# A depthwise 3x3 convolution on TensorE: from diagonal 128x128 weights to four 128x32 column tiles fed through DRAM

## The chip, the cores and the metric

The kernel runs on one NeuronCore of one Trainium2 chip. The metric is the device time of one execution in microseconds (us). The kernel before takes 1090.34 us, the median of three runs (1087.66 to 1090.42).

## What is computed

The input `x` has 16 images of 128 channels and 28x28 pixels. Cut to what matters:

```
h = conv3x3(group_norm(x), dw_w, groups=128)        # depthwise: 9 taps per channel
h = prune(relu(bn1(h + dw_b)), 4.0)
h = prune(relu(bn2(conv1x1(h, pw_w) + pw_b)), .001)
x = x + h
t = tokens(x)                                        # 784 tokens of 128 per image
q, k, v = (layer_norm(t) @ W.T >= threshold)         # 0/1 spikes
t = t + (causal(q @ k.T) > 0.1) @ v
t = t + top2_of_8_experts(layer_norm(t))             # 128 -> 512 -> gelu -> 128
out = image(t)
```

The threshold after the convolution turns small errors into 0 or 1. The convolution is therefore computed with more than f16 precision: the normalised input and the weights are each split into a high and a low f16 half.

## The kernel before, in words

The images go through a pipeline of five stages. In step k, image k is normalised, image k-1 is convolved, image k-2 gets its residual, layer norm and projections, image k-3 its attention, and image k-4 its routing: its rows are sent to the experts' regions in DRAM by 14 indirect DMAs from POOL (L503). The steps run until about 560 us. Then come 105 tiles of expert work, and a last pass that gathers the outputs; the diff touches neither. The order of each engine's instructions is written out by hand (the `body(step)` functions) and the engines meet at semaphores.

What the diff touches, by engine:

- **ACT**, `group_norm`: L830 writes the normalised image `xn64`, scaled, in f32; L834 writes its high half to `padx`, a plane with a border of zeros (30x30 values per channel). **POOL**, L485: the low half, `xn64` minus the high half. `padx` holds two images, so L834 waits for the convolution of the image before the last (`conv_ready`).
- **PE**, `conv` (L549 to L565): a depthwise tap as a matmul with a diagonal 128x128 weight matrix. Per tap and per half image (392 pixels) there are three products: high weight by high input, high by low, low by high. That makes 9 x 2 x 3 = 54 matmuls of 392 columns, all accumulated in `pair_a` in PSUM. They are cut into pieces that fill PE's waits in the step: 3 matmuls after each of three pieces of the attention's `scores` (L632), 9 ahead of `attend` (L647), 24 behind it, and 12 between the transposes of the layer norm's rows (`turn_xn`, L587) and the `queries` (L592).
- **DVE**, `make_taps`: makes the 18 diagonal matrices once, at the start.
- **SP**, L329 to L348: per step the copy of the routing input into `t_all` (L340), a second load of `x` for the residual (L343), and the load of the image after next (L348), which waits for `xn_ready`.

Other names of the rows: L581 transposes the residual's result, L659 and L661 transpose the routing input and multiply it by the router's weights, and DVE L1086 takes the layer norm's statistics of both. L1154 adds the attention to the residual, L862 on ACT copies the transposed rows from PSUM to SBUF for the projections, and L1140 on DVE makes the spikes. `pair_a` to `pair_d` are PSUM buffers.

In this kernel all pieces of the convolution, and what follows, stand in one function on PE:

## Time and profile before

| | |
|---|---|
| median of three runs | 1090.34 us |
| the profiled execution | 1091.99 us |
| its span, first to last instruction | 1090.2 us |
| mean granted TensorE clock | 0.861 of full speed |
| PE busy | 801.6 us, 74% |
| DVE, ACT, POOL busy | 599.9, 469.9, 489.2 us |

The profiled execution took 1.65 us more than the median. Busy times overlap, so they don't add up to the span; what an edit is worth is read in its stage. A row of the timeline has its start, its duration, the engine, the line, the operation, output and inputs, how many instructions it stands for, and in brackets the idle time of the engine before it with the releaser.

### The profile page before, as it was taken

What the parts mean: (1) busy time and instruction counts of PE and PEld (TensorE: products, weight loads), DVE (VectorE), ACT (ScalarE), POOL (GpSimd) and SP (SyncE); (2) the same over time, 40 slices, a digit from 0 to 9 for tenths busy, and PEclk for the clock granted to TensorE, in tenths of its full rate; (3) what the DMA queues carried; (4) which work ended last, traced back from release to release, by engine and by line L of the source; (5) the groups of instructions that cost most, each with busy time, mean ns of one, the idle gap of its engine ahead of it and who ended that gap; (6) DMA issues with size and microseconds to landing.
All of it is one profiled execution on the core that took longest, in us unless ns stands there. A gap on an engine that the chain in (4) does not pass through costs nothing.

```text
span 1090.2 us, 20118 instructions
## 1 busy us (share of the span) xinstructions
PE 801.6 (74%) x6460; PEld 581.4 (53%) x6460; DVE 599.9 (55%) x1804; ACT 469.9 (43%) x922; POOL 489.2 (45%) x501
## 2 busy tenths in 40 slices
PE   0899687777887678776748857658888788888624
PEld 0456354444553345443527746547777687778523
DVE  4678576655675448545663724436445454445547
ACT  1265345342554235523335725525555565556300
POOL 4010554455544453545444465555455555555400
PEclk9999998888988888888667968869989999999755
DMA  8211121121212111111113323222343333333994
GB/s 245 49 56 49 31 66 65 64 70 36 67 63 66 47 53 58 54 58 31 54 42 85 66 57 60 62 57 69 85 90 78 65 75 76 65 75 75 250 300 161
DMA packets 123037, 86.52 MB, mean 79 GB/s; under 512 B 96483, under 2 KB 105191, under 8 KB 122946
## 3 DMA queue, kind: packets, MB, share of 16 engines
q1 hardware_dynamic: 106034, 52.86, 20.1%
q0 software_dynamic: 13888, 26.03, 8.2%
q10 hardware_dynamic: 3024, 6.43, 1.6%
q8 instruction: 56, 0.92, 0.4%
q14 instruction: 35, 0.29, 0.1%
HBM read 30.50 MB, written 35.48 MB: 61 GB/s over the span
## 4 chain that ended last, share of the span: by engine, by line
PE 46%; issue 17%; DVE 16%; another core or an unknown queue 10%; ACT 6%; DMA 3%; POOL 1%; DVEq 0%; SPq 0%; ACTq 0%; POOLq 0%
PE pair_d L767 11%; PE pair_a L561 11%; PE pair_c L750 5%; PE pair_b L750 5%; DMA out<-w 2%; DVE p_area L1140 2%; ACT xb_x L940 2%; DVE st L1086 2%; PE pair_c L592 2%; PE pair_b L581 2%; PE pair_d L632 2%; ACT seen_g L872 1%; DVE xb_x L1377 1%; ACT seen_g L933 1%
## 5 line engine op out<-in xcount | busy, mean ns | idle before, releaser
L513 POOL DMA_INDIRECT expert_rows<-conv_y,dest x210 | 213.5, 1017 | 201.8 <-DVE conv_y L1393 152.2
L561 PE MATMUL pair_a<-conv_y,p_area 128*128 128x392 f16 x864 | 202.7, 371 | 74.2 <-issue 73.8
L503 POOL DMA_INDIRECT dispatched_rows<-p_area,pos x224 | 212.7, 949 | 97.9 <-issue 66.3
L767 PE MATMUL pair_d<-w,xb_x 128*128 x2520 | 195.3, 230 | 29.0 <-issue 28.7
L767 PEld LDWEIGHTS pair_d<-w,xb_x 128*128 128x128 f16 x2520 | 169.3, 103 | 40.3 <-issue 35.2
L940 ACT ACTIVATE xb_x<-seen_g 128x512 f16<-128x512 f32 x210 | 120.7, 625 | 149.2 <-remote 121.0
L561 PEld LDWEIGHTS pair_a<-conv_y,p_area 128*128 128x128 f16 x864 | 87.4, 106 | 166.1 <-issue 126.2
L1393 DVE TENSOR_TENSOR conv_y<-pair_d,share 128x256 f32<-128x256 f32 x105 | 44.4, 423 | 202.3 <-remote 171.9
L1377 DVE TENSOR_TENSOR xb_x<-seen_g,xb_x 128x512 f16<-128x512 f32 x210 | 135.7, 688 | 27.8 <-ACT xb_x L940 22.6
L750 PE MATMUL pair_c<-xrt,w 128*128 128x256 f16 x624 | 92.2, 290 | 35.2 <-issue 35.1
L750 PE MATMUL pair_b<-xrt,w 128*128 128x256 f16 x636 | 89.3, 286 | 17.6 <-issue 15.4
L485 POOL TENSOR_TENSOR conv_y<-conv_y 128x784 f16<-128x784 f32 x16 | 26.2, 1638 | 152.9 <-ACT conv_y L834 152.9
L750 PEld LDWEIGHTS pair_c<-xrt,w 128*128 x624 | 61.5, 103 | 53.2 <-issue 45.5
L890 ACT ACTIVATE root<-var 128x15 f32<-128x15 f32 x20 | 4.3, 214 | 173.8 <-issue 141.1
L933 ACT ACTIVATE seen_g<-pair_b 128x512 f32<-128x512 f32 x106 | 58.5, 591 | 46.5 <-remote 40.0
L750 PEld LDWEIGHTS pair_b<-xrt,w 128*128 x636 | 62.2, 103 | 30.7 <-issue 22.4
L1086 DVE BATCH_NORM_STATS2 st<-pair_d 112x6 f32<-112x128 f32 x98 | 20.8, 284 | 94.8 <-remote 93.6
L492 POOL TENSOR_TENSOR p_area<-p_area 112x896 f16<-112x896 f32 x14 | 25.5, 1824 | 88.0 <-ACT p_area L878 88.0
L933 ACT ACTIVATE seen_g<-pair_c 128x512 f32<-128x512 f32 x104 | 56.6, 592 | 10.7 <-remote 8.2
L853 ACT ACTIVATE p_area<-pair_b,shift,rstd 112x128 f32<-112x128 f32 x112 | 40.9, 466 | 33.9 <-DVE shift L1115 16.0
L764 PE MATMUL pair_d<-b,two_rows 128*128 x210 | 48.3, 230 | 9.4 <-DVE xb_x L1377 5.3
L592 PE MATMUL pair_c<-p_area,w_t 128*128 128x272 f32 (+1 forms) x128 | 49.5, 510 | 6.7 <-DVE p_area L1140 3.6
(224 smaller groups left out, 1154.7 us busy)
## 6 DMA issues: line engine op xcount, KB each, us to landing
xb_x<-in_x SPq DMA_DIRECT2D x32, 392.0 KB, 3.6
p_area<-expert_rows SPq DMA_DIRECT2D x12, 784.0 KB
t_all<-p_area SPq DMA_DIRECT2D x16, 392.0 KB, 2.9
out<-w ACTq DMA_DIRECT2D x16, 392.0 KB, 2.7
t_all<-in_L_ffn_W SPq DMA_DIRECT2D x16, 256.0 KB, 6.2
dispatched_rows<-p_area,pos POOLq DMA_INDIRECT x224
expert_rows<-conv_y,dest POOLq DMA_INDIRECT x210
w<-expert_rows SPq DMA_DIRECT2D x4, 784.0 KB, 14.1
```

Source lines behind the costliest of these rows:

```text
L503: pool.indirect_dma_start(xs, bass.IndirectOffsetOnAxis(ap=pos[:, u, t, k:k + 1].bitcast(U32), axis=0), rows[:, u, t, :].bitcast(U32), Non ...
L513: pool.indirect_dma_start(ys, bass.IndirectOffsetOnAxis(ap=dest[:, place, slot, s:s + 1].bitcast(U32), axis=0), y[:, t % STORE_DEEP, s, :] ...
L561: last = T.matmul(pa[:, h * BANK:h * BANK + HALF], tap_diag[:, wp, tap, :], padx[:, xp, u, ky + 14 * h:ky + 14 * h + 14, kx:kx + SIDE], st ...
L592: last = T.matmul(pc[:, c0:c1], w_t[:, w, :], xt[:, c0:c1], start=True, stop=True)
L750: last = T.matmul(hp[:, f * TILE:(f + 1) * TILE], w1[:, wp, bass.ds(w0 + f * P, P)], xrt[:, slot, xp, :], start=(m == 0), stop=(m == 2))
L764: T.matmul(dst, two_rows[:], b2[:, bass.ds(c0, P)], start=True, stop=False)
L767: last = T.matmul(dst, ghl[:, t % 2, gp, f * TILE + s * P:f * TILE + (s + 1) * P], w2[:, wp, bass.ds(w0 + f * P, P)], start=False, stop=(f ...
L933: A.activation(half_of(g, t, h), hp[:, h * BANK:(h + 1) * BANK], ACT.Gelu, scale=1.0 / WSCALE).then_inc(S["g_ready"], 1)
L940: A.activation(ghl[:, t % 2, 0, h * 2 * TILE:(h + 1) * 2 * TILE], half_of(g, t, h), ACT.Copy).then_inc(S["g_hi_ready"], 1)
L1086: last = V.bn_stats(st[:, 6 * (n0 + t):6 * (n0 + t) + 6], pair[0:TT, t * P:(t + 1) * P])
L1377: V.tensor_tensor(ghl[:, t % 2, 1, h * 2 * TILE:(h + 1) * 2 * TILE], gv(t, h), ghl[:, t % 2, 0, h * 2 * TILE:(h + 1) * 2 * TILE], ALU.subt ...
L1393: V.tensor_tensor(y[:, t % STORE_DEEP, :, :], pd[:, b0:b0 + 2 * P].rearrange("p (s c) -> p s c", s=2), bc_last(share[:, half, slot, :], P) ...
```

## The change

The image is no longer double buffered on its own channels; a second arrangement of it is. `plane` holds one image's high and low halves, 900 values each per channel. SP writes it to a DRAM tensor `conv_planes` (128 x 2 x 900 f16, 460.8 KB) and reads it back in four DMAs (32 partitions x 4 x 900 each, 921.6 KB together) into `stacked`, which has two buffers. In `stacked` the partitions 0 to 31 hold the high halves of 32 channels, 32 to 63 their low halves, 64 to 95 the high halves again, and 96 to 127 the low halves again, for each of four groups of 32 channels. One contraction over the 128 partitions then covers all four products of the halves, the low by low one too, and gives 32 channels. A tap and a half image need four matmuls of 128 rows by 32 columns, one per group, each on its own 32 columns of the array (`tile_position`): 9 x 2 x 4 = 72.

ACT L834 now waits until the plane before has left SBUF, and `conv` waits for `stacked`. The load of the image after next stands behind the five plane DMAs in SP's queue. The pieces of the convolution become 8, 8, 8 | 8 | 24 | 16 matmuls.

```
+            def stack_planes(i, j, u):
+                if some(64 * j):
+                    gate(f"stacked_{u}", 64 * j)
+                if some(i - 1):
+                    gate("conv_ready", i - 1)
+                gate("xhi_ready", i + 1)
+                gate("xlo_ready", i + 1)
+                sp.dma_start(planes[u].rearrange("n c x -> c n x"), plane[:, :, :]).then_inc(S["plane_out"], 16)
+                gate("plane_out", 16 * i + 16)
+                for s in range(PARTS):
+                    sp.dma_start(stacked[s * GROUP_CHANNELS:(s + 1) * GROUP_CHANNELS, u, :, :],
+                                 planes[u, s % 2].rearrange("(g p) x -> p g x", p=GROUP_CHANNELS)).then_inc(S[f"stacked_{u}"], 16)
...
+                if step.image(0):
+                    i, j, u = step.image(0)
+                    stack_planes(i, j, u)
                 if step.image(0) and (not isinstance(step.k, int) or step.k + 2 < IMAGES):
...
-            const(G.memset(padx[:], 0.0))
+            const(G.memset(plane[:, :, :], 0.0))
...
-                    pe.wait_ge(S["taps_ready"], 1)
-                    pe.wait_ge(S["xhi_ready"], i + 1)
-                    pe.wait_ge(S["xlo_ready"], i + 1)
-                for p in range(first, end):
-                    tap, h = p // 2, p % 2
+                    gate("taps_ready", 1)
+                    gate(f"stacked_{u}", 64 * j + 64)
+                for tap in range(first, end):
                     ky, kx = tap // 3, tap % 3
-                    for m, (wp, xp) in enumerate(((0, 0), (0, 1), (1, 0))):
-                        last = T.matmul(pa[:, h * BANK:h * BANK + HALF], tap_diag[:, wp, tap, :],
-                                        padx[:, xp, u, ky + 14 * h:ky + 14 * h + 14, kx:kx + SIDE],
-                                        start=(tap == 0 and m == 0), stop=(tap == TAPS - 1 and m == 2))
+                    for h in range(2):
+                        for g in range(PARTS):
+                            last = T.matmul(pa[g * GROUP_CHANNELS:(g + 1) * GROUP_CHANNELS, h * BANK:h * BANK + HALF], tap_w[:, g, tap, :],
+                                            stacked_rows[:, u, g, ky + 14 * h:ky + 14 * h + 14, kx:kx + SIDE],
+                                            start=(tap == 0), stop=(tap == TAPS - 1), tile_position=(0, g * GROUP_CHANNELS))
...
-                if some(i - 1):
-                    act.wait_ge(S["conv_ready"], i - 1)
+                if some(16 * i):
+                    act.wait_ge(S["plane_out"], 16 * i)
...
-                link(V.tensor_scalar(dw64[:, :], dw_w[:, :], WSCALE, None, ALU.mult))
-                for tap in range(TAPS):
-                    last = V.tensor_scalar(tap_diag[:, 0, tap, :], ident[:], dw64[:, tap:tap + 1], None, ALU.mult)
...
+                V.tensor_reduce(same[:, :], ident[:, :].rearrange("p (s c) -> p c s", s=PARTS), AX.X, ALU.add)
+                link(V.tensor_scalar(dw64[:, :, :], dw_w[:, :, :], WSCALE, None, ALU.mult))
+                link(V.tensor_copy(dw16[:, :, :], dw64[:, :, :]))
+                link(V.tensor_tensor(dw64[half:P, :, :], dw64[half:P, :, :], dw16[half:P, :, :], ALU.subtract))
+                V.tensor_tensor(tap_w[:, :, :, :].rearrange("p g t c -> p (g t) c"), bc_mid(same[:, :], PARTS * TAPS),
+                                bc_last(dw64[:, :, :].rearrange("p g t -> p (g t)"), GROUP_CHANNELS), ALU.mult).then_inc(S["taps_ready"], 1)
```

`gate` waits for a semaphore and raises another that nobody waits for. The nine taps' weights are loaded by four DMAs instead of one, so that each group of 32 partitions gets them.

PE's order in one step, from the convolution's third piece to `attend`, before (L561 is the convolution, L632 the scores, L659 and L661 the routing input):

```order
L561 MATMUL pair_a<-conv_y,p_area 128x392 x3
L632 MATMUL pair_b<-p_area 112x224
L632 MATMUL pair_d<-p_area 112x112
L581 MATMUL pair_b<-ident,xb_x 112x128 x7
L659 MATMUL pair_d<-ident,p_area 112x128 x7
L661 MATMUL pair_d<-wr_c,p_area 112x8 x7
L561 MATMUL pair_a<-conv_y,p_area 128x392 x9
```

The same place on PE in the changed kernel, where L597 is the convolution, L668 the scores, and L695 and L697 the routing input:

```order
L597 MATMUL pair_a<-conv_y,p_area 32x392 x8
L668 MATMUL pair_b<-p_area 112x224
L668 MATMUL pair_d<-p_area 112x112
L617 MATMUL pair_b<-ident,xb_x 112x128 x7
L695 MATMUL pair_d<-ident,p_area 112x128 x7
L697 MATMUL pair_d<-wr_c,p_area 112x8 x7
L597 MATMUL pair_a<-conv_y,p_area 32x392 x8
```

Three pieces of 3 matmuls stood ahead of the routing input's L661; three pieces of 8 stand there now, and the piece behind it goes from 9 to 8.

PE's order from the end of `attend` (L647) to the queries (L592), before:

```order
L647 MATMUL pair_c<-seen_g,p_area 128x112
L561 MATMUL pair_a<-conv_y,p_area 128x392 x24
L587 MATMUL pair_b<-ident,p_area 128x112 x7
L561 MATMUL pair_a<-conv_y,p_area 128x392 x12
L592 MATMUL pair_c<-p_area,w_t 128x512
```

And in the changed kernel (L683 is `attend`, L623 the transposes, L628 the queries):

```order
L683 MATMUL pair_c<-seen_g,p_area 128x112
L597 MATMUL pair_a<-conv_y,p_area 32x392 x24
L623 MATMUL pair_b<-ident,p_area 128x112 x7
L597 MATMUL pair_a<-conv_y,p_area 32x392 x16
L628 MATMUL pair_c<-p_area,w_t 128x512
```

The 24 stay 24, but are 6 tap halves of four tiles where they were 8 of three products; the piece ahead of the queries goes from 12 matmuls to 16.

SP's DMAs in one step of the steady part, before (L333 is a load of an expert's bias in the early steps):

```order
L333 DMA t_all<-in_L_ffn_b 1x512
L340 DMA t_all<-p_area 128x784
L343 DMA xb_x<-in_x 128x784
L348 DMA xb_x<-in_x 128x784
```

SP's DMAs in the same step of the changed kernel (L369, L372 and L380 are the three transfers above; L351 and L354 are new):

```order
L362 DMA t_all<-in_L_ffn_b 1x512
L369 DMA t_all<-p_area 128x784
L372 DMA xb_x<-in_x 128x784
L351 DMA conv_planes<-conv_y 128x2x900
L354 DMA conv_y<-conv_planes 32x4x900 x4
L380 DMA xb_x<-in_x 128x784
```

Five transfers stand ahead of the load of the image after next, and the second to fifth of them wait for the first to land.

## Rows read from the trace of the kernel before

**Rows 1.** The page's part 4, the chain that ended last: its shares by engine.

```profile
PE 46%; issue 17%; DVE 16%; another core or an unknown queue 10%; ACT 6%; DMA 3%; POOL 1%; DVEq 0%; SPq 0%; ACTq 0%; POOLq 0%
```

**Rows 2.** Part 5, the convolution: count, busy us, mean ns, idle before it.

```profile
L561 PE MATMUL pair_a<-conv_y,p_area 128*128 128x392 f16 x864 | 202.7, 371 | 74.2 <-issue 73.8
```

**Rows 3.** Timeline of POOL, one step (start, duration, instruction, [idle before, releaser]).

```profile
286.29 0.95 POOL L503 DMA_INDIRECT dispatched_rows<-p_area,pos  x1 [1.61 <-DVE pos L1202]
...
302.53 0.94 POOL L503 DMA_INDIRECT dispatched_rows<-p_area,pos  x1 [0.30 <-issue]
310.96 1.62 POOL L485 TENSOR_TENSOR conv_y<-conv_y 128x784 f16<-128x784 f32 x1 [7.49 <-ACT conv_y L834]
...
320.61 0.95 POOL L503 DMA_INDIRECT dispatched_rows<-p_area,pos  x1 [1.64 <-DVE pos L1202]
```

**Rows 4.** Timeline of PE in the same step.

```profile
290.26 1.45 PE L661 MATMUL pair_d<-wr_c,p_area 128*112 128x8 f32 x14
...
306.20 3.54 PE L561 MATMUL pair_a<-conv_y,p_area 128*128 128x392 f16 x11 [0.93 <-issue]
...
310.25 2.23 PE L561 MATMUL pair_a<-conv_y,p_area 128*128 128x392 f16 x12
312.32 1.48 PE L592 MATMUL pair_c<-p_area,w_t 128*128 128x512 f32 x4
...
320.46 0.66 PE L561 MATMUL pair_a<-conv_y,p_area 128*128 128x392 f16 x3
```

**Rows 5.** Timeline of DVE in the same step.

```profile
301.98 1.49 DVE L1086 BATCH_NORM_STATS2 st<-pair_d 112x6 f32<-112x128 f32 x7 [9.90 <-remote]
...
306.49 1.51 DVE L1154 TENSOR_TENSOR p_area<-pair_c,xb_x 128x784 f32<-128x784 f32 x1 [0.36 <-remote]
...
313.90 0.97 DVE L1140 TENSOR_SCALAR p_area<-pair_c 128x784 bf16<-128x784 f32 x1 [0.70 <-PE pair_c L592]
```

**Rows 6.** Timeline of ACT in the same step.

```profile
310.68 0.81 ACT L862 ACTIVATE p_area<-pair_b 128x784 f32<-128x784 f32 x1
```

**Rows 7.** Windows: length, PE PEld DVE ACT POOL busy, PEclk, DMA share, GB/s.

```profile
306.20:309.40 3.20, 3.20 (x10) 1.43 (x10) 2.92 (x9) 3.06 (x8) 0.00 (x0) 0.50 0.04 15
309.40:320.60 11.20, 10.35 (x64) 7.01 (x63) 10.08 (x32) 8.71 (x15) 3.45 (x2) 1.00 0.30 105
354.80:392.90 38.10, 28.25 (x147) 15.81 (x146) 20.34 (x76) 14.14 (x29) 16.69 (x17) 0.82 0.17 53
```

**Rows 8.** Timeline of POOL in the slower step, 354 to 379 us.

```profile
371.02 0.94 POOL L503 DMA_INDIRECT dispatched_rows<-p_area,pos  x1 [0.30 <-issue]
```

**Rows 9.** Timeline of DVE in the slower step.

```profile
373.32 1.49 DVE L1086 BATCH_NORM_STATS2 st<-pair_d 112x6 f32<-112x128 f32 x7 [12.74 <-remote]
```

**Rows 10.** DMA issues, 20 to 560 us: count, KB each, median us to landing.

```profile
xb_x<-in_x SPq DMA_DIRECT2D x28, 392.0 KB, 3.5
t_all<-p_area SPq DMA_DIRECT2D x15, 392.0 KB, 2.9
```

**Rows 11.** DMA issues over the whole span.

```profile
w<-expert_rows SPq DMA_DIRECT2D x4, 784.0 KB, 14.1
```

**Rows 12.** Timeline of a step without sends, 57 to 120 us.

```profile
68.11 0.66 PE L561 MATMUL pair_a<-conv_y,p_area 128*128 128x392 f16 x3
...
78.16 1.07 ACT L830 ACTIVATE conv_y<-xb_x,shift,gs 128x784 f32<-128x784 f32 x1
...
80.36 1.62 POOL L485 TENSOR_TENSOR conv_y<-conv_y 128x784 f16<-128x784 f32 x1 [20.11 <-ACT conv_y L834]
...
89.91 0.66 PE L561 MATMUL pair_a<-conv_y,p_area 128*128 128x392 f16 x3
```

**Rows 13.** Timeline of the start, 0 to 62 us.

```profile
23.45 3.81 DVE L1041 SCALAR_TENSOR_TENSOR p_area<-ident,dw,p_area 128x128 f16<-128x128 f32 x9
23.60 1.69 POOL L485 TENSOR_TENSOR conv_y<-conv_y 128x784 f16<-128x784 f32 x1 [11.21 <-ACT conv_y L834]
...
31.21 10.18 PE L561 MATMUL pair_a<-conv_y,p_area 128*128 128x392 f16 x54
```

More of the change, by code:

```diff
@@ L41 @@
 TAPS = 9
+PARTS, GROUP_CHANNELS = 4, 32
+PLANE = PAD * PAD
 EPS = 1e-5
@@ L73 @@
 POOL_CONSTS = 30
-W_LOADS = 17
+W_LOADS = 20
 GELU_HALF = FC // 2
@@ L90, in build @@
     ys = nc.dram_tensor("expert_rows", (2 * TOKENS, P), F32, kind="Internal").ap()
+    planes = nc.dram_tensor("conv_planes", (2, 2, P, PLANE), F16, kind="Internal").ap()
     x_img = a["x"].rearrange("b c h w -> b c (h w)")
@@ L112, in build @@
         chan = sb("chan", [P, 10], F32)
-        dw_w = sb("dw_w", [P, TAPS], F32)
-        dw64 = sb("dw64", [P, TAPS], F32)
+        dw_w = sb("dw_w", [P, PARTS, TAPS], F32)
+        dw64 = sb("dw64", [P, PARTS, TAPS], F32)
+        dw16 = sb("dw16", [P, PARTS, TAPS], F16)
+        same = sb("same", [P, GROUP_CHANNELS], F32)
         bn = sb("bn", [P, 2, 8], F32)
@@ L128, in build @@
         x1 = xb_x1[:, 2 * L:4 * L].rearrange("p (u l) -> p u l", u=2)
-        pad_words = 2 * PAD * PAD
+        pad_words = PLANE + PARTS * PLANE
         conv_y = sb("conv_y", [P, pad_words + 3 * L], F32)
-        padx = conv_y[:, 0:pad_words].bitcast(F16).rearrange("p (n u h w) -> p n u h w", n=2, u=2, h=PAD)
+        plane = conv_y[:, 0:PLANE].bitcast(F16).rearrange("p (n c) -> p n c", n=2)
+        padx = plane.rearrange("p n (h w) -> p n h w", h=PAD)
+        stacked = conv_y[:, PLANE:pad_words].bitcast(F16).rearrange("p (u g c) -> p u g c", u=2, g=PARTS)
+        stacked_rows = stacked.rearrange("p u g (h w) -> p u g h w", h=PAD)
         xn64 = conv_y[:, pad_words:pad_words + L]
@@ L326, in _, with gate @@
                 sp.dma_start(xs[r0:r0 + TILE, :].rearrange("(s p) c -> p s c", p=P), pad_rows[:, :, :].bitcast(U32)).then_inc(S["padded"], 16)
+            def gate(name, value):
+                sp.wait_ge(S[name], value)
+                sp.sem_inc(S["plane_gate"], 1)
+            def stack_planes(i, j, u):
[7 more added lines that the diff above has]
+                gate("plane_out", 16 * i + 16)
+                for s in range(PARTS):
+                    sp.dma_start(stacked[s * GROUP_CHANNELS:(s + 1) * GROUP_CHANNELS, u, :, :],
+                                 planes[u, s % 2].rearrange("(g p) x -> p g x", p=GROUP_CHANNELS)).then_inc(S[f"stacked_{u}"], 16)
             def body(step):
@@ L685, in body @@
                 if cnv:
-                    conv(cnv[0], cnv[2], 0, 1)
+                    conv(*cnv, 0, 1)
                 if att:
@@ L689, in body @@
                 if cnv:
-                    conv(cnv[0], cnv[2], 1, 2)
+                    conv(*cnv, 1, 2)
                 if att:
@@ L693, in body @@
                 if cnv:
-                    conv(cnv[0], cnv[2], 2, 3)
+                    conv(*cnv, 2, 3)
                 if att:
@@ L701, in body @@
                 if cnv:
-                    conv(cnv[0], cnv[2], 3, 6)
+                    conv(*cnv, 3, 4)
                 if att:
@@ L705, in body @@
                 if cnv:
-                    conv(cnv[0], cnv[2], 6, 14)
+                    conv(*cnv, 4, 7)
                 if add:
@@ L709, in body @@
                 if cnv:
-                    conv(cnv[0], cnv[2], 14, 18)
+                    conv(*cnv, 7, 9)
                 if add:
@@ L1035, in make_taps @@
                 link = Chain("dve_taps", 0)
-                link(V.tensor_scalar(dw64[:, :], dw_w[:, :], WSCALE, None, ALU.mult))
-                for tap in range(TAPS):
-                    last = V.tensor_scalar(tap_diag[:, 0, tap, :], ident[:], dw64[:, tap:tap + 1], None, ALU.mult)
-                link(last)
-                for tap in range(TAPS):
-                    last = V.scalar_tensor_tensor(out=tap_diag[:, 1, tap, :], in0=ident[:], scalar=dw64[:, tap:tap + 1],
-                                                  in1=tap_diag[:, 0, tap, :], op0=ALU.mult, op1=ALU.subtract)
-                last.then_inc(S["taps_ready"], 1)
+                half = PARTS // 2 * GROUP_CHANNELS
+                V.tensor_reduce(same[:, :], ident[:, :].rearrange("p (s c) -> p c s", s=PARTS), AX.X, ALU.add)
[4 more added lines that the diff above has]
+                                bc_last(dw64[:, :, :].rearrange("p g t -> p (g t)"), GROUP_CHANNELS), ALU.mult).then_inc(S["taps_ready"], 1)
             def group_sums(part, image):
```

22 lines of the change are left out of this document (13 added, 9 removed).

## The prediction, before the result was known

> **What bounds the kernel now.** I read the chain that ended last first, to see that no engine holds the whole span: PE has 46% of it, "issue" 17%, DVE 16% [rows 1]. Then the groups by line: the convolution's 864 matmuls are busy for 202.7 us, and 74.2 us of idle time ahead of them is put down to "issue", time in which PE waited for nothing that the profile shows [rows 2]. So a shorter convolution is not simply worth its busy time. Where it is waited for is read from the timeline of one step, engine by engine, and from a step without sends beside it.
>
> In a step with sends, POOL issues 14 indirect DMAs from 286.29 to 303.47 (302.53 + 0.94) and the next step's first one at 320.61, a period of 34.3 us [rows 3]. PE ends the routing input's L661 at 291.71 [rows 4], yet DVE, which reads its result, is let go only at 301.98 after 9.90 idle; it reads the attention's result at 306.49, 3.0 us after the last send ended [rows 5]. In this stretch PE creeps. So the first half of a step follows the sends and not the matmuls. The tail (306.49 to 320.61, 14.1 us) is a chain through ACT, DVE, PE and POOL. In it PE does 11 convolution matmuls in 3.54 us, 12 in 2.23, and then the queries at 312.32 [rows 4], for which DVE waits 0.70 [rows 5]. Clock: 0.50 of full speed from 306.20 to 309.40, full speed behind it, that is 1.2 and 2.4 GHz [rows 7]. POOL's timeline has 12 such groups of sends that overlap a convolution.
>
> A step without sends takes 89.91 - 68.11 = 21.80 us [rows 12]. There PE fills waits for ACT and DVE with convolution pieces.
>
> **The change, part by part.** The profiled execution is 1091.99, of which 1.8 lies outside the span and stays; it is 1.65 above the median, which I take off at the end.
>
> *The tiles.* One matmul of 392 columns follows the next after (2.23 - 0.33)/11 = 0.17 us at full clock (0.33 is one by itself: three take 0.66 = 2 x 0.17 + 0.33) and 0.33 at half (3.54 less one over 10) [rows 4]. Before: 54 x 0.17 = 9.3 us per image. Column tiles aren't in the trace. If the four tiles of a group run beside each other it costs about one pitch, 0.17; if one after another, 0.69. I take 0.23, near the lower bound, because no two of them share columns of the array: 18 groups, 4.1 us. The 5.2 us saved per image are hidden in the first half of a step, by the sends or by ACT and DVE; only the piece ahead of the queries is on the path.
>
> The Trainium skill ("TensorE: Matmul & The Clock Gate", Part 3, Measured speedup vs the span model) has three column tiles of 512 columns at 2.38 times the speed of the same three in turn; scaled to four, 3.2 times, an estimate of 0.21 us per group and 3.9 per image, and the sum stays as it is. The same part (The mechanism) says a weight load passes a running matmul only where the row group differs, and here every tile takes all rows: that speaks for rival B below. No row of before shows either.
>
> *Start.* 18 diagonal matrices on DVE (the last nine took 3.81 us) and a bigger memset go, five small operations come; the taps end earlier than they are needed, so nothing. The first convolution runs from 31.21 to 41.39 with nothing between its 54 matmuls; its low half was ready at 23.60 + 1.69 = 25.29 [rows 13]. With the planes' path of 8.8 us (next) it starts at 34.1 and takes 4.1 us at full clock to 8.3 at half: it ends between 38.2 and 42.4, -3.2 to +1.0. I take **-1**.
>
> *The planes' path* from the end of the low half to `stacked`: two gates, 0.2, estimated from the gap between dependent instructions; the plane out, 460.8 KB, by the copy of 392 KB (401.4 thousand bytes) that took 2.9 [rows 10]: 3.3; then four reads of 230 KB. Bounds for these: 3.5, the time of one load of x [rows 10], if they run at once at better speed; 3.5 x 921.6/401.4 = 8.0 if by bytes. I take 5.3, nearer the first, since that row holds a fixed part that is paid once. Sum 8.8, bounds 6.6 to 11.6; under load, by the row of 784 KB that took 14.1 [rows 11], the 1382 KB of both ways could take 25, the far end.
>
> The Trainium skill ("DMA: Bandwidth & Descriptors", Anatomy of one DMA) fits about 2 us and bytes at 436 GB/s: an estimate of 3.1 + 4.1 = 7.2, which is under the slack of 7.9 below and would take the two plus terms out of the sum. The x load by that fit is 2.9, where the row shows 3.5, so I stay above it.
>
> *First steps, without sends.* First conv piece to L830 is 78.16 - 68.11 = 10.05, L830 to the end of the low half 81.98 - 78.16 = 3.82, then 7.93 slack to the next conv piece [rows 12]. With 8.8 in place of 7.93, PE waits 0.87 at the first piece, and the scores queued behind it, ACT's reading of them and the layer norm wait too. Four steps: **+3.5** (bounds: 6.6 is hidden, 0; 11.6 is +15).
>
> *Tail of the 12 steps with sends.* The piece ahead of the queries becomes 4 groups, 0.9 us instead of 2.07 (310.25 to 312.32). But the queries also need ACT's L862, which ends at 310.68 + 0.81 = 311.49 [rows 6]: at most 0.83 earlier. Against it: the granted clock came back at 309.40 after 3.2 us of full PE work on the 11 matmuls [rows 7]. These get shorter, the clock may come back later, and the queries (1.48 at full clock) may run slower, up to +1.5. I take -0.4 each: **-5** (bounds -10 to +8).
>
> *Late planes and more instructions in the send window.* The low half ends at 312.58, the next piece starts at 320.46, slack 7.88 [rows 3, 4]: PE would wait 0.9, beside sends that have started. And 24 matmuls instead of 9 stand ahead of L661, 15 more with their weight loads, in the window where PE creeps. How dear a late signal is, one step shows: DVE was let go at 373.32, after the last send's end (371.96) [rows 8, 9], and that step took 38.1 [rows 7] against 34.3, +3.8. That is what lies queued behind: all of the layer norm and routing. I take one step in eight or so as pushed over, 0.5 each: **+6** (bounds 0 to 46).
>
> *Hidden:* ACT's L834 waits until the plane before has left; that is one step back, over 20 us. The load of x for the image after next moves behind five plane DMAs, about 9 us; two steps hide it, and if not, it would cost up to 9 us in the first steps only. POOL's queue is unchanged.
>
> Sum: -1 + 3.5 - 5 + 6 = +3.5, so 1095.5 for an execution like the profiled one and **1094** as a median. A difference under 0.3%, 3.3 us, can't be told from none. The forecast's own range is 1082 to 1106.
>
> **Rivals.**
>
> A, *the signals cross the sends' end.* The 15 more matmuls and the late planes push the routing input's signal beyond the sends in half to all of the steps. For it: one step already does, and in the step of the rows only 1.5 us (303.47 - 301.98) are left. Against: in its shown place L661 ended 11.8 us before the sends did. Six to twelve steps by 3.8, with the plus terms at the start: 1094 - 6 + 23 to 46 = 1111 to 1134; it decides from a PE delay of 1.5 us in the window on. Chance 0.27.
>
> B, *the change doesn't do what it says*: tiles of one group run in turn, 18 x 0.69 = 12.4 us per image against 9.3. The piece ahead of the queries takes 2.8, +0.7 x 12, the first image ends 3.2 later still, and the longer pieces push signals late as in A for about two steps: 1094 + 5 (the tail's gain lost) + 8 + 4 = 1111. Chance 0.08.
>
> C, *faster.* The planes land within 7.9, the whole 0.83 comes in 12 steps (-10), the first image -3: 1077. If less PE work behind `attend` also brings the attention's signal from 3.0 to about 1 us behind the sends, another -2 x 12: down to 1054. For it: PE's stretch of half clock follows the creep, and less of PE is needed. Against: that signal follows the sends' end whatever PE has left. Range 1056 to 1085, chance 0.25.
>
> **How the numbers follow.** Forecast 0.40, A 0.27, B 0.08, C 0.25. In the forecast's case (1082 to 1106 about 1094) I put 0.07 faster, 0.15 same, 0.18 slower. Faster 0.25 + 0.07 = 0.32, same 0.15, slower 0.27 + 0.08 + 0.18 = 0.53. The range 1068 to 1130 leaves out the far part of C (about 0.1) and the top of A with the unlikely 14.1 row (0.1).
>
> **What would show it.** Tiles: starts of four matmuls of one group almost together, and 24 of them in about 1.4 us at full clock; 4 us would be B. Planes: the time from the end of the low half on POOL to the first piece on PE, 8.8, and whether PE's idle time ahead of it names a DMA. Tail: queries 0.8 earlier after L830, or a half clock under them. A: steps of 38 us rather than 34, with DVE's reading of the routing result behind the last send. C: steps under 33.5 us. I am wrong if the expert part, from about 560 us on, differs by more than 2 us, since the diff doesn't touch it.

## The result, and the profile after

The changed kernel takes 1162.75 us (median of ten runs, 1157.84 to 1167.80) against 1088.76 us of the kernel before in the same comparison (1082.73 to 1091.62): a ratio of 1.069, 95% interval 1.066 to 1.072. It is 74 us slower. The profiled execution has a span of 1162.9 us and a mean granted clock of 0.793 (0.861 before).

The page of the changed kernel: its shares of the chain of waits (part 4) and the convolution's group (part 5; count, busy us, mean ns, idle before it).

```profile
PE 31%; another core or an unknown queue 17%; issue 16%; DVE 15%; ACT 9%; DMA 7%; SPq 3%; POOL 1%; DVEq 0%; ACTq 0%; POOLq 0%
...
L597 PE MATMUL pair_a<-conv_y,p_area 128*32 128x392 f16 x1152 | 99.5, 447 | 44.4 <-DMA conv_y<-conv_planes 22.2
```

The convolution's busy time has halved, 99.5 us against 202.7 [rows 2], and it all but left the chain: L561 had 11% of it, L597 has 2%, and PE's share is 31% against 46% [rows 1]. In its place came DMA (3% before, 7% now) and time that the profile can't assign (10%, now 17%).

One step, as in [rows 3 to 6], on POOL (start, duration, instruction, count, idle before and releaser):

```profile
290.13 0.94 POOL L535 DMA_INDIRECT dispatched_rows<-p_area,pos  x1 [2.33 <-DVE pos L1237]
...
306.69 0.94 POOL L535 DMA_INDIRECT dispatched_rows<-p_area,pos  x1 [0.30 <-issue]
318.89 1.62 POOL L517 TENSOR_TENSOR conv_y<-conv_y 128x784 f16<-128x784 f32 x1 [11.27 <-ACT conv_y L870]
...
330.52 0.94 POOL L535 DMA_INDIRECT dispatched_rows<-p_area,pos  x1 [4.15 <-DVE pos L1237]
```

The step takes 330.52 - 290.13 = 40.39 us, where it took 34.33. The 14 sends still end 17.50 us after they begin (306.69 + 0.94). The low half, POOL's L517, starts 28.76 after the first send, where it started 24.67: **4.09 us** lost there. From it to the next first send it is 11.63 against 9.65: **1.98 us** more. The same step on DVE, the statistics of the routing input and the attention's addition:

```profile
310.10 1.49 DVE L1121 BATCH_NORM_STATS2 st<-pair_d 112x6 f32<-112x128 f32 x7 [8.50 <-remote]
...
314.17 1.48 DVE L1189 TENSOR_TENSOR p_area<-pair_c,xb_x 128x784 f32<-128x784 f32 x1
```

They start 19.97 and 24.04 after the first send; before it was 15.69 and 20.20 [rows 5]. DVE's work between them is a chain of 4.1 us. So the routing input's result now arrives 2.5 us behind the last send's end, and the attention's addition, which used to wait for its own signal, waits for that chain. On PE:

```profile
291.60 0.67 PE L597 MATMUL pair_a<-conv_y,p_area 128*32 128x392 f16 x8 [1.19 <-DMA conv_y<-conv_planes]
...
298.37 1.45 PE L697 MATMUL pair_d<-wr_c,p_area 128*112 128x8 f32 x14
...
310.02 1.84 PE L597 MATMUL pair_a<-conv_y,p_area 128*32 128x392 f16 x19 [0.89 <-issue]
316.88 1.57 PE L623 MATMUL pair_b<-ident,p_area 112*128 112x112 f32 x7 [5.02 <-ACT p_area L889]
...
319.81 2.92 PE L628 MATMUL pair_c<-p_area,w_t 128*128 128x512 f32 x4
...
331.06 0.52 PE L597 MATMUL pair_a<-conv_y,p_area 128*32 128x392 f16 x8 [0.38 <-DMA conv_y<-conv_planes]
```

PE had computed this result at 298.37 + 1.45 = 299.82, ten us earlier. The first piece waited 1.19 us for the planes. Later PE idles 5.02 us ahead of the transposes L623, and the queries L628 take 2.92 us for what took 1.48 [rows 4]. The windows of that stretch (length, PE PEld DVE ACT POOL busy, PEclk, DMA share, GB/s) show why:

```profile
310.00:317.00 7.00, 1.96 (x20) 0.88 (x20) 6.38 (x30) 2.93 (x9) 0.00 (x0) 0.50 0.03 11
317.00:320.00 3.00, 3.00 (x24) 1.74 (x25) 2.86 (x13) 2.34 (x4) 1.11 (x1) 0.50 0.73 243
```

The granted clock is 0.50, that is 1.2 GHz, up to 320 us. Before, it rose at 309.40, after PE had been busy for 3.2 us without a gap [rows 7]; here PE was busy for 1.96 of 7 us.

At the start, on SP and on PE:

```profile
21.22 5.51 SPq L336 DMA_DIRECT2D dispatched_rows<-pad_rows  x8
26.95 0.37 SPq L351 DMA_DIRECT2D conv_planes<-conv_y  x1
34.97 1.77 SPq L354 DMA_DIRECT2D conv_y<-conv_planes  x4
```

```profile
41.29 5.52 PE L597 MATMUL pair_a<-conv_y,p_area 128*32 128x392 f16 x72 [11.98 <-DMA conv_y<-conv_planes]
```

The first image's low half ended at 23.69 (POOL's L517 at 22.08, 1.61 long). The write of the planes was issued at 26.95, behind the eight writes of padding rows, and its reads at 34.97; the first convolution starts at 41.29, where it started at 31.21 [rows 13]. That is 17.6 us for the path, and 10.1 us lost. In the steady part SP shows the path as

```profile
320.60 0.38 SPq L351 DMA_DIRECT2D conv_planes<-conv_y  x1
324.07 1.75 SPq L354 DMA_DIRECT2D conv_y<-conv_planes  x4
```

and PE goes on at 331.06, 10.55 us after the end of the low half (318.89 + 1.62 = 320.51).

In the steps without sends the clock has fallen too. Two stretches of the changed kernel and two of the kernel before (columns as above):

```profile
60.00:82.00 22.00, 15.99 (x110) 9.21 (x102) 12.71 (x39) 8.99 (x17) 1.62 (x1) 0.77 0.30 80
82.00:106.00 24.00, 18.52 (x135) 10.89 (x135) 16.17 (x46) 10.79 (x22) 1.62 (x1) 0.86 0.39 110
```

```profile
46.00:68.00 22.00, 19.52 (x105) 11.49 (x104) 15.26 (x46) 10.12 (x18) 1.62 (x1) 1.00 0.07 19
68.00:90.00 22.00, 20.86 (x122) 13.06 (x121) 17.33 (x48) 12.13 (x23) 1.62 (x1) 1.00 0.17 56
```

Where the 72.7 us of span went, from the starts of each image's first convolution matmul in the two timelines: 10.1 up to the first image; 6.8 from the first to the fifth (92.3 us against 85.5); 52.8 in the eleven steps from the fifth to the sixteenth (432.5 against 379.7, 4.8 each); 2.8 in the step behind it. The expert part gave back nothing and took nothing.

### The profile page after: what moved, and what is told of

The parts are those of the page before. It is cut to its first block, busy times and chain, and to the rows that moved or that the text cites. A ratio compares the mean times of both kernels' runs of the same rounds, so it can differ in the third digit from the quotient of the medians.

```text
span 1162.9 us, 20868 instructions
## 1 busy us (share of the span) xinstructions
PE 781.5 (67%) x6748; PEld 556.4 (48%) x6748; DVE 603.8 (52%) x1790; ACT 469.3 (40%) x922; POOL 487.7 (42%) x501
## 4 chain that ended last, share of the span: by engine, by line
PE 31%; another core or an unknown queue 17%; issue 16%; DVE 15%; ACT 9%; DMA 7%; SPq 3%; POOL 1%; DVEq 0%; ACTq 0%; POOLq 0%
PE pair_d L803 9%; PE pair_b L786 5%; PE pair_c L786 4%; DVE st L1121 3%; ACT p_area L889 3%; PE pair_c L628 3%; PE pair_a L597 2%; DMA conv_y<-conv_planes 2%; DMA out<-w 2%; DMA conv_planes<-conv_y 2%; ACT xb_x L976 2%; DVE p_area L1175 2%; ACT seen_g L908 2%; ACT seen_g L969 1%
## 5 line engine op out<-in xcount | busy, mean ns | idle before, releaser
L803 PEld LDWEIGHTS pair_d<-w,xb_x 128*128 128x128 f16 x2520 | 165.0, 101 | 59.6 <-issue 54.3
L597 PE MATMUL pair_a<-conv_y,p_area 128*32 128x392 f16 x1152 | 99.5, 447 | 44.4 <-DMA conv_y<-conv_planes 22.2
L517 POOL TENSOR_TENSOR conv_y<-conv_y 128x784 f16<-128x784 f32 x16 | 26.3, 1644 | 218.9 <-ACT conv_y L870 218.9
L786 PE MATMUL pair_c<-xrt,w 128*128 128x256 f16 x624 | 88.1, 285 | 18.8 <-issue 18.4
L683 PE MATMUL pair_c<-seen_g,p_area 112*128 112x392 bf16 (+6 forms) x176 | 45.3, 381 | 39.4 <-issue 35.6
L597 PEld LDWEIGHTS pair_a<-conv_y,p_area 128*32 128x32 f16 x1152 | 30.4, 113 | 85.7 <-issue 79.8
L623 PE MATMUL pair_b<-ident,p_area 112*128 112x112 f32 x112 | 24.8, 390 | 68.8 <-ACT p_area L889 58.8
L628 PE MATMUL pair_c<-p_area,w_t 128*128 128x272 f32 (+1 forms) x128 | 66.7, 655 | 5.9 <-DVE p_area L1189 4.7
L969 ACT ACTIVATE seen_g<-pair_c 128x512 f32<-128x512 f32 x104 | 56.7, 590 | 13.4 <-remote 10.8
L623 PEld LDWEIGHTS pair_b<-ident,p_area 112*128 112x128 f32 x112 | 19.0, 215 | 79.8 <-ACT p_area L889 67.3
```

The costliest lines, as they stand in the source:

```text
L597: last = T.matmul(pa[g * GROUP_CHANNELS:(g + 1) * GROUP_CHANNELS, h * BANK:h * BANK + HALF], tap_w[:, g, tap, :], stacked_rows[:, u, g, ky ...
L628: last = T.matmul(pc[:, c0:c1], w_t[:, w, :], xt[:, c0:c1], start=True, stop=True)
L683: last = T.matmul(pc[:, h * BANK + l0 - h * HALF:h * BANK + HALF], sv[:, t * P:(t + 1) * P], seen[:, t * L + l0:t * L + (h + 1) * HALF], s ...
L786: last = T.matmul(hp[:, f * TILE:(f + 1) * TILE], w1[:, wp, bass.ds(w0 + f * P, P)], xrt[:, slot, xp, :], start=(m == 0), stop=(m == 2))
L803: last = T.matmul(dst, ghl[:, t % 2, gp, f * TILE + s * P:f * TILE + (s + 1) * P], w2[:, wp, bass.ds(w0 + f * P, P)], start=False, stop=(f ...
L969: A.activation(half_of(g, t, h), hp[:, h * BANK:(h + 1) * BANK], ACT.Gelu, scale=1.0 / WSCALE).then_inc(S["g_ready"], 1)
```

## The experiments

Two theories stood against each other. COUNT: the tiles are more PE instructions, and PE's signals come late by count while POOL sends. LATE PLANES (or TIME): PE comes late because it waits for the planes. Counts here are matmuls and weight loads that started, in the trace, since the first send of a step. While POOL sends, PE at some point begins to creep; I take the end of the last 1 us in which 8 or more of these instructions started. In the kernel before that is after 110 to 149 of them, 7.9 to 11.4 us into the sends; in the changed kernel after 132 to 164, 10.7 to 14.3 us into them (both without the step at the edge of the program's loop, at 428.26 and 490.40 us, whose row of sends has a gap). The counts overlap widely, the times barely. And the routing input's result was seen by DVE mostly when 59 to 63 further PE instructions had started, or 2.3 to 3.0 us behind the sends' end if that came first. Its last matmul is number 76 to 85 before and 111 to 115 after. All ratios are to the kernel before on the same chip, whose median was between 1076 and 1092 us in the comparisons.

**More instructions or more time.** Two edits of the kernel before, at the first piece of the convolution:

```
+ for _ in range(16):                                  # e1_tiny
+     T.matmul(pa[:, BANK:BANK + 8], tap_diag[:, 0, 0, :], padx[:, 0, u, 0, 0:8], start=True, stop=True)
...
+ for _ in range(4):                                   # e2_long
+     T.matmul(pa[:, BANK:BANK + HALF], tap_diag[:, 0, 0, :], padx[:, 0, u, 0:14, 0:SIDE], start=True, stop=True)
```

> The kernel before, with 16 more matmuls of 8 columns ahead of the first piece of each image's convolution: 32 more PE instructions with their weight loads, some 0.7 us of PE work (seven such took 0.32 us). Theory COUNT: from the start of the sends PE gets through about 110 to 150 instructions and then creeps until the sends end; the routing input's signal now stands at instruction 110 instead of 78, so DVE sees it only 2.9 us behind the sends' end (20 us after their start) and the attention follows at 24 instead of 20: about 3.9 us in each of some 12 steps, 1125 to 1145 us. Theory TIME (what counts is that PE comes late, here by 0.7 us): 1088 to 1100 us.

> The same place, but 4 more matmuls of 392 columns in place of the 16 small ones: 8 more PE instructions, the same 0.7 us of PE work. COUNT: the signal stands at instruction 86, inside what PE gets through or a few into the creep, so 1088 to 1102 us and at least 25 us under the run with 16 small ones. TIME: the same as the run with 16 small ones, within 6 us.

Measured: 1.040 (1.034 to 1.046), 44 us, with the small ones, and 1.007 (1.003 to 1.010) with the long ones. In the first run one step reads on POOL and on DVE:

```profile
271.58 0.95 POOL L503 DMA_INDIRECT dispatched_rows<-p_area,pos  x1 [1.85 <-DVE pos L1204]
...
287.80 0.94 POOL L503 DMA_INDIRECT dispatched_rows<-p_area,pos  x1 [0.30 <-issue]
...
310.78 0.94 POOL L503 DMA_INDIRECT dispatched_rows<-p_area,pos  x1 [1.61 <-DVE pos L1204]
```

```profile
291.42 1.48 DVE L1088 BATCH_NORM_STATS2 st<-pair_d 112x6 f32<-112x128 f32 x7 [12.00 <-remote]
...
295.48 1.48 DVE L1156 TENSOR_TENSOR p_area<-pair_c,xb_x 128x784 f32<-128x784 f32 x1
```

The routing input is seen 19.84 us and the attention 23.90 after the first send, within 0.15 of the changed kernel's 19.97 and 24.04; the step takes 39.2 us. With the long ones, POOL's first send and DVE:

```profile
258.99 0.95 POOL L503 DMA_INDIRECT dispatched_rows<-p_area,pos  x1 [1.88 <-DVE pos L1204]
```

```profile
271.07 1.48 DVE L1088 BATCH_NORM_STATS2 st<-pair_d 112x6 f32<-112x128 f32 x7 [6.23 <-remote]
...
279.03 1.51 DVE L1156 TENSOR_TENSOR p_area<-pair_c,xb_x 128x784 f32<-128x784 f32 x1 [3.61 <-issue]
```

12.08 and 20.04 after it; in the kernel before it is 10.1 to 15.7 in most steps, and 20.2. In five other steps of this run it is 17.0 to 18.5, in two of them past the sends' end. In nine of the twelve steps PE also ended the routing input 0.3 to 3.5 us later with the small ones than with the long ones. The steps whose first sends stand at 497.59 (small) and 466.99 (long) are free of that; on PE (L663 is the routing input here) and DVE:

```profile
502.41 1.45 PE L663 MATMUL pair_d<-wr_c,p_area 128*112 128x8 f32 x14
...
516.69 1.48 DVE L1088 BATCH_NORM_STATS2 st<-pair_d 112x6 f32<-112x128 f32 x7 [11.95 <-remote]
```

```profile
471.93 1.45 PE L663 MATMUL pair_d<-wr_c,p_area 128*112 128x8 f32 x14
...
476.96 1.48 DVE L1088 BATCH_NORM_STATS2 st<-pair_d 112x6 f32<-112x128 f32 x7 [4.11 <-remote]
```

PE ended it 6.27 and 6.39 us after the first send, as number 106 and 90, and it was seen 19.10 and 9.97 after it. That is COUNT: 32 instructions of some 0.7 us of work cost 37 us more than 8 instructions of about the same work.

**The trip without the tiles, the tiles without the trip.** The kernel before with the planes' trip and its wait (nothing reads `stacked`; the `stack_planes` of the change, and 864 of 900 values back), and the changed kernel with the trip for two images only:

```
+ gate(f"stacked_{u}", 64 * j + 64)                    # e3_trip, in the old conv
...
+ if not isinstance(i, int) or i >= 2: return          # e4_stale, in stack_planes
- gate(f"stacked_{u}", 64 * j + 64)
+ gate(f"stacked_{u}", 64)
- act.wait_ge(S["plane_out"], 16 * i)
+ act.wait_ge(S["plane_out"], 16 * min(i, 2) if isinstance(i, int) else 32)
```

> The kernel before with its 54 matmuls and its own input, but with the planes' round trip through DRAM as in the changed kernel (864 of 900 values are read back, and nothing uses them), SP's order as there, and PE's first piece of the convolution waiting for the trip to land. Theory COUNT: late planes alone shift PE by 1 to 2.5 us at the first piece but leave the signal at instruction 78; the first image costs about 10 us and three steps 2 each as in the changed kernel, the steps with sends 0 to 2 each: 1105 to 1130 us. Theory LATE PLANES (the wait is what pushes the signals past the sends' end): all of the loss comes back, 1145 to 1170 us.

> The changed kernel, but only the first two images take the trip; the convolutions of the others read these two again (their results are not the reference's), so PE waits for no planes after the second image and SP's DMAs of the planes are gone. 72 tiles as in the changed kernel. COUNT: the routing input's signal is still seen 20 us after the sends' start, steps of 38 to 40 us stay, and only the first steps' waits go: 1140 to 1160 us. LATE PLANES: steps of 34 us again, 1095 to 1110 us (the first image's 10 us stay).

Measured: 1.025 (1.018 to 1.032) with the trip alone, 1.061 (1.054 to 1.067) with the tiles alone, both what COUNT expected. The trip pays 8.8 us at the first image, 7.3 more up to the fifth, and a few steps of 37 to 39 us where its wait pushed the signals over. The tiles without trip, one step on POOL and DVE:

```profile
289.15 0.94 POOL L537 DMA_INDIRECT dispatched_rows<-p_area,pos  x1 [4.15 <-DVE pos L1239]
...
327.30 0.94 POOL L537 DMA_INDIRECT dispatched_rows<-p_area,pos  x1 [2.04 <-DVE pos L1239]
```

```profile
308.98 1.48 DVE L1123 BATCH_NORM_STATS2 st<-pair_d 112x6 f32<-112x128 f32 x7 [11.97 <-remote]
...
313.04 1.48 DVE L1191 TENSOR_TENSOR p_area<-pair_c,xb_x 128x784 f32<-128x784 f32 x1
```

19.83 and 23.89 again, a step of 38.2, and no planes to wait for. Nearly the whole loss is there with the tiles. The two parts don't add up: each alone already pushes signals to the same place, 2.3 to 3.0 us behind the sends. The early steps teach the same: without trip the first matmuls of images 3 to 5 start at 82.4, 106.8 and 133.9, with it at 82.3, 106.5 and 133.6. From the first image to the fifth it is 85.5 us before, 92.8 with the trip alone, 91.6 with the tiles alone (two of these images still with the trip) and 92.3 with both. Either alone costs there what both cost, so the planes' wait, to which I gave these steps, is only one of two causes.

**Pieces behind the attention.** All pieces of the convolution that stood ahead of `attend` go into the piece behind it, in the kernel before (its pieces of 3, 3, 3 and 9 matmuls join the 24) and in the changed one (56 tiles; the diff is of this one):

```
- if cnv: conv(*cnv, 0, 1)
- if cnv: conv(*cnv, 1, 2)
- if cnv: conv(*cnv, 2, 3)
- if cnv: conv(*cnv, 3, 4)
- if cnv: conv(*cnv, 4, 7)
+ if cnv: conv(*cnv, 0, 7)
```

> The kernel before with its convolution's pieces ahead of the attention (3, 3, 3 and 9 matmuls) moved into the piece behind it, which becomes 42; 54 matmuls and 12 ahead of the queries as before. COUNT: the routing input's signal stands at instruction 60 behind the sends' start instead of 78, and the 63 instructions that follow it fit into what PE gets through (110 to 150), so it is seen at about 8 to 9 us; the attention's stands at 82 and is seen at 10 to 18 instead of 20. Steps with sends of 26 to 33 us instead of 34, 0.92 to 0.98 of the time before. TIME (PE's work is the same, only later): no gain, 0.99 to 1.02.

> The changed kernel with the same move: no piece of the convolution ahead of the attention, 56 tiles behind it and 16 ahead of the queries. COUNT: the signal stands at 64 instead of 112, and the planes' wait moves behind the attention: steps of 27 to 35 us, 0.94 to 1.01 of the time before, the first image's 10 us and a slow clock in the tail staying. LATE PLANES: steps of 34 to 36, 1.01 to 1.03. Were it the tiles themselves, nothing would come back, 1.05 or more.

Measured: 1.015 (1.009 to 1.021) for the kernel before, a miss for COUNT and in the range of TIME, and 1.005 (1.002 to 1.008) for the changed one. The changed kernel gets 6% back by the order of its instructions alone. The miss is in the second signal. POOL's first and last sends and DVE in a step of the changed kernel so ordered:

```profile
258.45 0.94 POOL L535 DMA_INDIRECT dispatched_rows<-p_area,pos  x1 [1.90 <-DVE pos L1229]
...
274.65 0.94 POOL L535 DMA_INDIRECT dispatched_rows<-p_area,pos  x1 [0.30 <-issue]
```

```profile
268.41 1.48 DVE L1113 BATCH_NORM_STATS2 st<-pair_d 112x6 f32<-112x128 f32 x7 [4.45 <-remote]
...
278.37 1.57 DVE L1181 TENSOR_TENSOR p_area<-pair_c,xb_x 128x784 f32<-128x784 f32 x1 [5.82 <-issue]
```

The routing input (number 63 to 67) is seen 9.96 us after the first send instead of 20. But the attention's last matmul is number 85 to 89, 63 more make 148 to 152, which PE doesn't reach, and it is seen at 19.92, 2.8 us behind the sends' end. In the kernel before it is the same (19.9 in most steps), and the 42 full matmuls behind the attention make the steps without sends longer: the first matmuls of images 2 to 5 stand 25 us apart.

**A hole in the sends.** POOL waits for the attention after 6 of 14 sends:

```
  for t in range(NT):
+     if t == 3 and (not isinstance(i, int) or i + 3 <= IMAGES):   # t == 2 in e12
+         gate("att_ready", i + 3)
      send_rows(u, t)
```

> The kernel before with one wait more on POOL: after 6 of a step's 14 sends it waits until PE has done the next step's attention, and then sends the other 8. COUNT, sharpened by the runs so far (PE's signals come 63 of its instructions later or 2.9 us behind the end of an unbroken row of sends): in the hole the routing input's and the attention's signals come at once, DVE adds the attention at 10 to 13 us instead of 20, the second batch ends at about 19 to 22, and a step takes 25 to 30 us: 0.91 to 0.97 of the time before. If the signals don't come with the hole (the sends are not what holds them), POOL waits for a signal that is late anyway, the sends end 3 to 12 us later and the steps get longer: 1.01 to 1.10.

> The changed kernel with the same wait. COUNT: the same gain as there, and the step no longer pays for the tiles' instructions: what is left of the change's loss is the first image's 10 us, 2 us in each early step and the slow clock of the tail; 0.94 to 1.01 of the time before, 0.88 to 0.95 of the changed kernel. LATE PLANES: the planes are waited for at the first piece whatever POOL does: 1.04 or more.

> The unchanged kernel with POOL's wait after 4 of 14 sends instead of 6. PE's signals then come 2.5 us sooner (at about 6 us), but 10 sends are left for behind the attention, and the low half, which stands behind them on POOL, ends 1 to 2.5 us later. If the signals still set the step: 0.90 to 0.935. If POOL sets it now: 0.935 to 0.97.

Measured: **0.938 (0.934 to 0.942)** for the kernel before with the hole, 1024 us, the fastest of all; 1.017 (1.011 to 1.022) for the changed kernel with it, between its two expectations; 0.961 (0.956 to 0.966) with the hole after 4 sends. On POOL and DVE in the first of these:

```profile
233.14 0.95 POOL L505 DMA_INDIRECT dispatched_rows<-p_area,pos  x1 [1.61 <-DVE pos L1204]
...
239.39 0.95 POOL L505 DMA_INDIRECT dispatched_rows<-p_area,pos  x1 [0.30 <-issue]
242.80 0.94 POOL L505 DMA_INDIRECT dispatched_rows<-p_area,pos  x1 [2.46 <-PE pair_c L649]
...
262.46 0.95 POOL L505 DMA_INDIRECT dispatched_rows<-p_area,pos  x1 [1.61 <-DVE pos L1204]
```

```profile
241.81 1.49 DVE L1088 BATCH_NORM_STATS2 st<-pair_d 112x6 f32<-112x128 f32 x7 [3.59 <-remote]
...
245.94 1.49 DVE L1156 TENSOR_TENSOR p_area<-pair_c,xb_x 128x784 f32<-128x784 f32 x1
```

The sends stop at 240.34 and DVE sees the routing input 1.47 us later, the attention is added 12.80 after the first send, and the step takes 29.32. With the hole after 4 sends, the hole is open when PE ends the routing input, and in seven of the twelve steps DVE sees it 0.04 to 0.13 us later. The one step of the changed kernel that did not go over has a gap by itself: at the edge of the program's loop its second send starts 2.60 us behind the first one's end, and DVE sees the routing input 6.40 us after the first send, 0.4 behind PE's end. So it is the unbroken row of sends that holds PE's signals back. In the changed kernel the hole brings 5%, but now the planes' wait decides: PE waits 0.8 to 5.1 us for them ahead of the first piece in each of the twelve steps, and the routing input's last matmul ends 10.8 to 14.1 us after the first send in all steps but one, in the kernel before with the hole 4.4 to 6.2. With the hole after 4 sends POOL's low half comes later, as the second of its expectations said.

**Both moves, the start, and the clock.** The changed kernel with its pieces behind the attention and the hole; the first without the hole, with SP's padding writes moved behind the second image's planes; and matmuls with weights of zero in PE's idle time:

```
+ def filler(u):                                       # e7: 14, in all steps; e13: 14, if moe; e14: 10 and 10, if moe
+     for _ in range(14):
+         T.matmul(pa[:, 0:HALF], zero_w[:, :], stacked_rows[:, u, 0, 0:14, 0:SIDE], start=False, stop=False)
...
                 if cnv:
                     conv(*cnv, 4, 7)
+                    filler(cnv[2])
...
+ if isinstance(step.k, int) and step.k == 1: pads()   # e10, behind the load of the image after next
```

> The changed kernel with both moves: all pieces of the convolution behind the attention, and POOL's wait for the attention after 6 of 14 sends. With the hole alone it is 1.017 of before, where the unchanged kernel with the hole is 0.938. If the rest of the loss is the planes' wait at the first piece (the first piece stands 9.4 to 11.5 us behind the end of the low half, where the unchanged kernel with the hole has 5.8 to 11.4), the move hides it: 0.92 to 0.97. If it is the slow clock and the first image, which the move doesn't touch: 0.98 to 1.02.

> The changed kernel with all pieces of the convolution behind the attention, as in an earlier run (1.005 of before), and with SP's eight writes of padding rows moved from ahead of the first image's planes to behind the second image's. If these writes are what makes the first image's planes late (first matmul 10 us later than before, the trip 14 us instead of 10), 4 to 8 us come back: 0.997 to 1.001. If it is the weights' loads, which stay ahead: no difference, 1.003 to 1.007.

> The changed kernel with 14 more matmuls of 392 columns, with weights of zero, behind the 24 tiles that follow the attention: PE works 2.4 to 4.8 us where it idles 5 us ahead of the row transposes, and the result is the same. Theory CLOCK (the tail is 2 us longer because the granted clock is at half in it, which follows from PE's idle time): the queries' pair is back at 0.59 us from 1.22 and the steps lose about 2 us each, 15 to 30 us under the changed kernel, ratio 1.04 to 1.055 to before. Rival (the tail's 2 us have another source, and the work costs): the changed kernel's time or more, 1.065 to 1.09.

> The changed kernel with 14 matmuls with weights of zero behind the 24 tiles, in the steps with sends alone (in an earlier run they stood in all steps, and the first steps became up to 1.5 us longer). CLOCK: each of 12 steps loses about 2 us, 1.042 to 1.055 of the time before, against 1.069 of the changed kernel. If the clock costs nothing that the step waits for: 1.065 or more.

> The changed kernel with its pieces behind the attention and POOL's wait (0.985 of before), and in the steps with sends 10 matmuls with weights of zero ahead of the row transposes and 10 behind them. There the queries' pair took 1.19 us in every step, half clock, and steps took 31 to 35 us against 28 to 32 of the unchanged kernel with POOL's wait. CLOCK: queries at 0.6 to 0.7 and 1 to 2 us less per step, 0.96 to 0.975. If the added work costs as much as the clock gives: 0.98 to 1.00.

Both moves: 0.985 (0.978 to 0.992). The move hides the planes' wait and brings 3 points, less than the 0.92 to 0.97 that was expected of it; what is left lies in the range that the expectation gave to the slow clock and the first image. The start: 1.005 (1.003 to 1.008), no gain in all. But its expectation read that as "the weights' loads", and the timeline says otherwise: the first convolution starts at 34.5 instead of 42.5, so the padding writes did hold the planes; moved, they hold the third image's, whose convolution starts 32.1 us after the second's instead of 22.2.

The filler in all steps: 1.061 (1.055 to 1.067), short of its expectation, since three of the four steps up to the fifth image got 1.1 to 2.1 us longer. In the steps with sends alone: 1.057 (1.053 to 1.060), about 13 us under the changed kernel's 1.069 and just outside what I expected. In the changed kernel, on PE,

```profile
398.04 1.57 PE L623 MATMUL pair_b<-ident,p_area 112*128 112x112 f32 x7 [4.57 <-ACT p_area L889]
...
400.97 2.98 PE L628 MATMUL pair_c<-p_area,w_t 128*128 128x512 f32 x4
```

and in the same step with filler (L607 is the filler, L634 the queries), and the window from the queries on (columns as above):

```profile
394.53 2.87 PE L607 MATMUL pair_a<-conv_y,zero_w 128*128 128x392 f16 x14
...
401.09 1.56 PE L634 MATMUL pair_c<-p_area,w_t 128*128 128x512 f32 x4 [0.98 <-ACT p_area L906]
```

```profile
401.00:405.00 4.00, 3.91 (x21) 2.90 (x22) 3.79 (x10) 3.91 (x9) 1.03 (x1) 1.00 0.31 117
```

The queries take 1.56 us instead of 2.98, at a granted clock of 1.00 where it was 0.50 (400.05 to 404.05 us of the changed kernel). That holds in eleven of the twelve steps with sends, but in the first four of them the stretch from the low half to the next send still takes 10.9 to 11.0 us, as in three of the first four steps of the kernel before. On top of both moves the filler gives 0.967 (0.964 to 0.971). It brought the queries' pair to 0.67 or 0.70 us in six of eleven steps with a further convolution, and these took 30.0 to 31.0 us but for one of 37.0; the five where the pair still took 1.19 to 1.22 took 32.7 to 34.8. Without filler the pair took 1.19 to 1.22 in all twelve steps, and these took 30.6 to 35.3.

## Why the prediction was wrong

- **The failed step** is the last term, late planes and more instructions in the send window: "I take one step in eight or so as pushed over, 0.5 each: +6". Eleven of the twelve steps went over, where it was one before. In ten of them that is new, and the attention's addition came 3.2 to 4.0 us later in nine of these and 2.4 in the last: 37 us, and 40 with the other two steps. Rival A was this mechanism, with its price and its place, at a chance of 0.27. Its range ended at 1134, because it kept my values for the start and the tail. I weighed it by L661's end, 11.8 us ahead of the sends' end, that is by time; e1 and e2 show that the number of instructions is what counts. The slower step [rows 7 to 9] already showed how thin the margin was.
- **The tail had the wrong sign**: -5 against about +16. Seven of the twelve steps take 16.3 to 16.5 us from the attention's addition to the next first send, 1.2 to 2.7 more than the same steps before; in the 4 us behind the start of their low half the granted clock is 0.50 to 0.54. In three others it is 0.77 to 0.84 there, and they take 14.2 to 14.6, from 1.3 less to 1.3 more than before. I had named the cause, "the clock may come back later", and priced it up to +1.5, but took the gain. Less work on PE cost here because the work had kept the clock up: the filler, which computes nothing, gives some of it back.
- **The start**: -1 against +10.1. The path of the planes was priced from steady rows, and at the start it stood behind the eight writes of padding rows; with these moved, the first convolution started 8.0 us earlier.
- **First steps**: +3.5 against +6.8; the sign right, the size half. The trip alone gives 7.3, the tiles nearly as much without it, and which of the two it is in the changed kernel stays open.
- **The planes' path**: 8.8 taken, 10.55 measured, inside its bounds. The read was the part too small: 5.3 taken, 7.0 from the issue at 324.07 to PE's start at 331.06. The Trainium skill's fit ("DMA: Bandwidth & Descriptors", Anatomy of one DMA), which the page gives for DMAs issued from GpSimd, makes 7.2 for both ways and was further off.
- **The tiles**: right that they run beside each other, and a little dear at 0.23. In the changed kernel 19 of them take 1.84 us at half clock (PE's rows of the step above), (1.84 - 0.51)/18 = 0.074 each with 0.51 for one by itself, 0.30 for a group of four; by their starts in the trace the four of a group begin within 0.05 us and the groups follow each other by 0.32. At full clock, in the changed kernel with both moves, PE's timeline and its window:

```profile
326.11 1.20 PE L599 MATMUL pair_a<-conv_y,p_area 128*32 128x392 f16 x21
```

```profile
320.00:330.00 10.00, 8.84 (x99) 6.07 (x99) 6.21 (x28) 2.22 (x6) 6.43 (x7) 1.00 0.13 38
```

(1.20 - 0.33)/20 = 0.044, 0.17 for a group: four column tiles cost what one matmul costs. Rival B is out. The estimate of 0.21 from the Trainium skill's table ("TensorE: Matmul & The Clock Gate", Part 3, Measured speedup vs the span model) was too high here. The Trainium skill's rule on weight loads (the same part, The mechanism) does not hold here: every tile takes all rows, and 22 weight loads ran from 326.11 to 327.02 us beside these matmuls. A row of before had shown as much for whole matmuls: in its first window [rows 7] PE is busy for all of the 3.20 us and its weight loads for 1.43 of them.
- The expert part is unchanged, as said; rival C did not come about.

What stays open: why PE creeps and its signals wait while POOL issues its sends. The runs show when (the count of instructions, the sends' end, the hole), but not how one engine holds up the other.

## What to carry to other kernels

Where one engine's signals arrive late while another issues DMAs in an unbroken row, count the waiting engine's instructions in that window, not its busy time, and break the row where the signal is needed: one wait on POOL was worth 6% here. Before you take work off TensorE, look at the granted clock behind it; a busy engine that nobody waits for may be what keeps the waited-for matmuls at full speed. Price a round trip through DRAM at the moment when the queues are fullest: the same path took 10.6 us in a steady step and 17.6 at the start.

## What the runs showed of the hardware that was not expected

- While POOL issued its row of indirect DMAs, PE's results were mostly seen by other engines after 59 to 63 further PE instructions, or 2.3 to 3.0 us behind the row's end, whichever came first. In a hole of the row they were mostly seen 1.1 to 1.5 us after it began, or within 0.03 to 0.13 us of the matmul's end where the hole was already open. The Trainium skill ("TensorE: Matmul & The Clock Gate", Part 3, The mechanism) speaks of a 64-deep reorder window in PE. The 63 is near it; whether it is the same thing, no run here shows.
- In nearly all steps with an unbroken row PE got through 106 to 166 instructions from the first send and then crept at 4 per us or fewer, whatever the time that these had taken (8 to 16 us).
- Four column tiles of 128x32 by 392 columns ran in 0.17 us per group at full clock, the time from one 128x128 matmul of 392 columns to the next.
